# Quantising weights and scaling y on ScalarE instead of VectorE, with the biases added elsewhere

## The chip, the cores and the metric

The kernel runs on the 8 cores of one Trainium2 chip. Each core takes one of the 8 sequences (4096 tokens of 1024 features) and does the whole layer for it; the cores don't talk to each other. The metric is the device time of the slowest core in microseconds.

A core has TensorE (PE, the matmuls), VectorE (DVE), ScalarE (ACT), GpSimd (POOL) and SyncE (SP, which here only starts DMAs). Each engine runs its own instructions in order, and they wait for each other on semaphores.

## What is computed

The reference, cut to what matters:

```python
def _ternary(w):
    scale = jnp.maximum(jnp.mean(jnp.abs(w)), 1e-08)
    return jnp.clip(jnp.round(w / scale), -1.0, 1.0)

def attn(x):                       # x is already layer-normed once
    normed = layernorm(x) * ln_g + ln_b
    h = silu(normed @ W_hidden + b_hidden)
    v, gate = h[..., :2048], h[..., 2048:]
    qk = silu(normed @ W_qk + b_qk)
    q, k = qk * os_gamma[0] + os_beta[0], qk * os_gamma[1] + os_beta[1]
    attn = softmax(einsum('bid,biD->bdD', q, k) / seq_len)
    out = v * sum(attn, -1)[:, None, :] * gate
    return out @ W_out + b_out + x

def ffn(x):
    h = gelu(x @ _ternary(W1).T + b1)
    return h @ _ternary(W2).T + b2

x = x + attn(layernorm(x))
x = x + ffn(layernorm(x))          # the argument is y below
```

W1 is 4096 x 1024, W2 is 1024 x 4096. Both are made ternary inside the kernel, in 64 pieces of 128 x 1024.

## The kernel before

The program is written out engine by engine; each `@block` function is the queue of one engine, and its order is the order of the code.

**Stages.** Stage 1 normalises x, transposes it and makes qk (matmuls L919). Stage 2 makes the 2048 x 2048 product of q and k (L933) and its softmax. Stage 3 makes the attention output, stage 4 is the FFN. The change touches stage 3, the border to stage 4, and one step inside stage 4.

**Stage 3** goes through 8 groups g of 512 tokens. In each group 16 steps k = 16g + j make a column block of v and one of the gate: two chains of 8 matmuls (L985) into PSUM banks (2k + h) % 4, two silus with a bias column on ScalarE (`silu(k)`, L849) into a ring of four k, and a product of the two on DVE (`gated(k)`, L663) into `a_sb`. TensorE may write the banks of k once silu has read those of k - 2. Then L1011 multiplies the 16 blocks of `a_sb` with W_out, for each of the group's 4 tiles t of 128 tokens in two halves m of 16 matmuls; its first chain waits for each block of `a_sb` in turn, and each chain for the addition of the chain four before it (`s_x1`).

Around L1011 a tile goes this way. SP reloads x into one of three buffers `xr` (`reload_x`, L374). DVE scales it (`residual`, L668: x times `ra` plus `rb`). GpSimd adds the output bias (`add_bout`, L468). DVE adds the two halves from PSUM (`second_norm`, L678), takes mean and variance (L524, L527) and adds epsilon (`pin`, L682). GpSimd raises that to the power -1/2 (L490). DVE makes y (`second_scale`, L689) in one of two buffers `ybuf`. GpSimd stores y (L495), adds the FFN's second bias to x1 (L496) and stores x1 (L499). The buffer `xr` comes free for the tile three later when x1 is stored.

**Weights** are handled beside this. `SUM_AT` spreads the 64 absolute sums (ScalarE, L864) over k = 16 to 61. After k = 65 a tiny matmul (L995) gives the means. `QUANT_AT` spreads the 64 pieces over k = 66 to 121, 64 pieces in 56 k. A piece is loaded by SP into one of three buffers `quantst` (`load_quant`, L362; piece i + 3 when piece i is done, `s_q2`). DVE quantises it in two passes: `is_lt` against -scale/2 into `wtmp` (L700), then `is_gt` against scale/2 minus `wtmp` into fp8 (L712). Four pieces make a block a: two of W1, which stay, and two of W2 in one of two buffers `w2blk`. GpSimd makes five sums of a W2 block (`sums_of_w2`, L477), SP stores block and sums (`store_w2`, L368), and the second pass over block a waits until block a - 2 is summed and stored. In DVE's queue `quantise(i)` stands behind `gated(k)` of its k, and in front of `gated(k + 1)`.

**Stage 4** goes through 8 groups again: 256 matmuls L1028 (y transposed, from `nt4`, times W1), gelu on ScalarE (L887), sums of h on DVE (L771), 224 matmuls L1049 (seven products instead of eight for each pair of tiles), and additions onto x1 (DVE, L785), which SP reloads into a ring of four buffers `xo`. The transposing loads of y come from ScalarE's queue, one of 512 tokens a group (`load_yt`, L875); the first two stand behind the last silu.

## Time and profile before

| | us |
|---|---|
| two runs timed | 2105.97 and 2420.11 (median 2263.04) |
| the profiled execution | 2105.01 |
| its span on the slowest core | 2103.5 |
| TensorE busy | 2012.9 |
| DVE, ScalarE, GpSimd busy | 1033.4, 629.1, 540.2 |

Times of single rows are microseconds from the start of the span of the slowest core (core 3). The eight cores lie between 2096.4 and 2103.5 us. Busy times of TensorE are modelled from pipelined matmuls.

### The profile page before, as it was taken

How to read it: one execution, taken by the hardware profiler on the slowest of the kernel's cores; microseconds unless marked ns; L12 is line 12 of the kernel's file. 1: busy time of each engine (PE TensorE's matmuls, PEld its weight loads, DVE VectorE, ACT ScalarE, POOL GpSimd, SP SyncE). 2: the span in 40 equal slices, each digit the busy share in tenths (PEclk: the TensorE clock that was granted, in tenths of full speed). 3: DMA queues.
4: the chain of work that ended last, by engine and by line, in shares of the span. 5: the costliest groups of instructions: out<-in, count | busy, mean ns of one | idle time of the engine just before them, and what ended most of it. 6: DMA issues, size and time to landing. Idle time of an engine off the chain costs nothing.

```text
span 2103.5 us, 27936 instructions; the slowest of 8 cores (2096.4 to 2103.5 us)
## 1 busy us (share of the span) xinstructions
PE 2012.9 (96%) x9658; PEld 942.2 (45%) x9658; DVE 1033.4 (49%) x1454; ACT 629.1 (30%) x979; POOL 540.2 (26%) x461
## 2 busy tenths in 40 slices
PE   3999999999899999999988999999999999999999
PEld 1444444555544444444433444444444444444444
DVE  4488823357844415387979783323232323231313
ACT  1566621112335373331303123030303030303030
POOL 4677730000004314256566654000000000000000
PEclk9999999999999999999989999999999999999999
DMA  9223212232168576254646457112121212120201
GB/s 195 88 91 112 101 61 41 41 61 61 41 228 288 181 261 205 71 192 168 197 163 197 155 145 247 47 41 61 41 61 41 61 41 67 34 71 31 75 26 41
DMA packets 98936, 227.37 MB, mean 108 GB/s; under 512 B 41072, under 2 KB 49392, under 8 KB 96496
## 3 DMA queue, kind: packets, MB, share of 16 engines
q1 hardware_dynamic: 48960, 169.89, 24.2%
q0 software_dynamic: 15232, 45.10, 7.9%
q10 hardware_dynamic: 34608, 10.60, 3.1%
q8 instruction: 81, 1.33, 0.2%
q14 instruction: 55, 0.45, 0.1%
HBM read 172.08 MB, written 57.67 MB: 109 GB/s over the span
## 4 chain that ended last, share of the span: by engine, by line
PE 81%; DVE 8%; DMA 5%; issue 4%; POOL 1%; ACT 0%; DVEq 0%; POOLq 0%; SPq 0%; ACTq 0%
PE psum L1028 21%; PE psum L1049 18%; PE psum L985 12%; PE psum L919 10%; PE psum L933 10%; PE psum L1011 8%; DVE nrow L700 2%; DMA qk<-wout 2%; DMA qk<-w 1%; DMA wa<-wqk 1%; DVE qk L712 1%; DVE gb L689 1%; POOL xs L496 1%; DVE qk L642 1%; DVE qk L645 1%
## 5 line engine op out<-in xcount | busy, mean ns | idle before, releaser
L985 PE MATMUL psum<-nt,qk 128*128 128x512 bf16 x2048 | 447.0, 381 | 6.1 <-ACT brep L849 3.4
L1028 PE MATMUL psum<-nt,qk 128*128 128x512 bf16 x2048 | 443.3, 379 | 0.0
L887 ACT ACTIVATE wa<-psum,pp 128x512 bf16<-128x512 f32 x256 | 175.9, 688 | 602.1 <-PE psum L1028 602.1
L985 PEld LDWEIGHTS psum<-nt,qk 128*128 128x128 bf16 x2048 | 200.9, 98 | 249.8 <-issue 11.2
L1028 PEld LDWEIGHTS psum<-nt,qk 128*128 128x128 fp8e4 x2048 | 200.4, 98 | 241.6
L849 ACT ACTIVATE brep<-psum,pp 128x512 bf16<-128x512 f32 x248 | 169.6, 687 | 427.1 <-PE psum L985 407.3
L771 DVE TENSOR_TENSOR qk<-wa 128x512 bf16<-128x512 bf16 x256 | 88.7, 418 | 352.5 <-ACT wa L887 352.5
L1011 PE MATMUL psum<-wa,qk 128*128 128x512 bf16 x1024 | 230.8, 387 | 31.1 <-DVE qk L663 30.6
L919 PE MATMUL psum<-wa,nt 128*128 128x512 bf16 x1024 | 233.0, 386 | 18.5 <-DMA wa<-wqk 9.1
L933 PE MATMUL psum<-qk 128*128 128x512 bf16 (+3 forms) x1280 | 241.7, 351 | 0.9 <-ACT qk L812 0.9
L1049 PE MATMUL psum<-qk 128*128 128x512 fp8e4 x1024 | 223.6, 379 | 0.0
L785 DVE TENSOR_TENSOR xs<-xs,psum 128x512 f32<-128x512 f32 x144 | 94.5, 684 | 199.7 <-PE psum L1049 199.7
L933 PEld LDWEIGHTS psum<-qk 128*128 128x128 bf16 x1280 | 125.8, 99 | 113.0 <-issue 5.2
L1011 PEld LDWEIGHTS psum<-wa,qk 128*128 128x128 bf16 x1024 | 101.6, 99 | 159.0 <-issue 43.5
L456 POOL TENSOR_TENSOR csum<-csum,qk 128x512 f32<-128x512 f32 x124 | 151.7, 1224 | 65.8 <-ACT qk L812 61.1
L919 PEld LDWEIGHTS psum<-wa,nt 128*128 128x128 bf16 x1024 | 99.8, 99 | 137.4 <-issue 27.9
L1049 PEld LDWEIGHTS psum<-qk 128*128 128x128 bf16 x1024 | 100.2, 98 | 120.8
L663 DVE TENSOR_TENSOR qk<-brep 128x512 bf16<-128x512 bf16 x124 | 71.4, 580 | 121.5 <-ACT brep L849 121.4
L468 POOL TENSOR_TENSOR xs<-xs,qk 128x1024 f32<-128x1024 f32 x32 | 76.2, 2381 | 203.4 <-DVE xs L668 203.4
L1049 PE MATMUL psum<-qk,wa 128*128 128x512 fp8e4 x512 | 113.1, 379 | 0.0
L812 ACT ACTIVATE qk<-psum 128x512 bf16<-128x512 f32 x128 | 76.4, 597 | 97.0 <-PE psum L919 96.8
L689 DVE TENSOR_SCALAR gb<-xs,mv,rs 128x1024 bf16<-128x1024 f32 x32 | 69.3, 2167 | 41.6 <-POOL rs L490 41.6
...
## 6 DMA issues: line engine op xcount, KB each, us to landing
...
```

Of the source, the lines that this page charges most:

```text
L456: g.tensor_tensor(out=dst, in0=dst, in1=src, op=ALU.add).then_inc(s_cs, 1)
L689: v.tensor_scalar(out=ybuf[t % 2], in0=xr[t % 3], scalar1=mv[:, 2 * t:2 * t + 1], scalar2=rs[:, t:t + 1], op0=ALU.subtract, op1=ALU.mult). ...
L771: v.tensor_tensor(out=dst.rearrange("p (j m) -> p j m", m=128), in0=hblock(c0, pair, 4 * q, 4 * q + 4), in1=hblock(c1, pair, 4 * q, 4 * q ...
L785: v.tensor_tensor(out=x1, in0=x1, in1=bank(4 + (7 * pair + m) % 4), op=ALU.add if sign > 0 else ALU.subtract).then_inc(s_o, 1)
L849: a.activation(out=vg(k, h), in_=bank((2 * k + h) % 4), func=AF.Silu, bias=bhid_pp[:, 16 * h + j:16 * h + j + 1]).then_inc(s_vg, 1)
L887: a.activation(out=h_sb[j], in_=bank(k % 4), func=AF.Gelu, bias=fb1_pp[:, j:j + 1]).then_inc(s_h, 1)
L919: mm = p.matmul(bank(k % PRJ_BANKS), nt4[:, (t // 4) % 2, c, (t % 4) * 128:(t % 4 + 1) * 128], wqk_sb[c][:, n * 512:(n + 1) * 512], start= ...
L933: mm = p.matmul(bank(k % 4, (b1 - b0) * 128), qk4[:, i, t, :], blocks(b0, b1, t), start=(t == 0), stop=(t == NT - 1))
L985: mm = p.matmul(bank((2 * k + h) % 4), whid_sb[c][:, (16 * h + j) * 128:(16 * h + j + 1) * 128], nt4[:, g % 2, c, :], start=(c == 0), stop ...
L1011: mm = p.matmul(bank(4 + m % 4), a_sb[j][:, (t % 4) * 128:(t % 4 + 1) * 128], wout_sb[j][:, n * 512:(n + 1) * 512], start=(j == 0), stop=( ...
L1028: mm = p.matmul(bank(k % 4), w1q_sb[c][:, j * 128:(j + 1) * 128], nt4[:, g % 2, c, :], start=(c == 0), stop=(c == 7))
L1049: mm = p.matmul(bank(4 + n % 4), left, w2c[:, j, w, :], start=(j == 0), stop=(j == 15))
```

## The change

- **y** is made by ScalarE: `Identity` with scale `rs` and bias `ra` = -mean x `rs`. GpSimd makes that bias, one column, after the power. For tiles 4g to 4g + 2 the pass stands in ScalarE's queue ahead of the next group's first silu, for the fourth tile behind that group's second silu; the last four stand behind the last silu.
- **Biases:** the output bias comes in with the residual (one operation with two inputs on DVE), `rb` with the addition from PSUM. The FFN's second bias is loaded later, to another place, and added by GpSimd to x1 in stage 4, after its reload and ahead of DVE's additions.
- **Transposing loads:** those of the first 1024 tokens come from SP, as eight of one tile each, four among the steps of group 7 and four behind it. The others stay on ScalarE.
- **Quantising:** DVE clips a piece in place to +-1.4 scale (min, max). ScalarE then makes two passes: times 1/scale plus 1.5 x 2^23, in place, and minus that number into fp8. Its passes for the pieces of k - 1 stand behind `silu(k)`, at k = 15 of a group those of k too. The waits for GpSimd's sums and SP's stores of block a - 2 move with the second pass. GpSimd's sums of a group's blocks all stand ahead of that group's first power.

The diff, cut to its core:

```diff
         a_sb = [qk[:, 49152 + j * 512:49152 + (j + 1) * 512] for j in range(16)]
-        boutrow, fb2row = work[:, 4096:5120], work[:, 5120:6144]
+        boutrow, fb2row = work[:, 4096:5120], brep[:, 1024:2048]
...
-    sp.dma_start(out=fb2row, in_=fb2_d.partition_broadcast(128)).then_inc(s_rows, 16)
...
+    def load_yt(t):
+        sp.wait_ge(s_yst[t % 2], 16 * (t // 2 + 1))
+        sp.wait_ge(s_hid, 32 * (7 + t // 4))
+        sp.dma_start_transpose(
+            out=nt4[:, t // 4, :, (t % 4) * 128:(t % 4 + 1) * 128],
+            in_=rows(y_h, t)).then_inc(s_yt[t // 4], 16)
...
                     store_w2(i // 4 - 1)
+            if g == 7 and j in (1, 5, 9, 13):
+                load_yt(j // 4)
...
     store_w2(15)
+    for t in range(4, 8):
+        load_yt(t)
...
     sp.wait_ge(s_a, 128)
+    sp.dma_start(out=fb2row, in_=fb2_d.partition_broadcast(128)).then_inc(s_rows, 16)
...
-    def add_bout(t):
-        g.wait_ge(s_r1, t + 1)
-        g.tensor_tensor(out=xr[t % 3], in0=xr[t % 3], in1=boutrow, op=ALU.add
-                        ).then_inc(s_r2, 1)
...
-    g.wait_ge(s_rows, 32)
-    add_bout(0)
...
             for a in range(16):
-                if 4 * t + 8 <= QUANT_AT[4 * a + 3] < 4 * t + 16:
+                if 4 * t <= QUANT_AT[4 * a + 3] < 4 * t + 16:
...
         g.tensor_tensor(out=rs[:, t:t + 1], in0=pin[:, t % 4:t % 4 + 1],
-                        in1=half[:, 0:1], op=ALU.pow).then_inc(s_pow3, 1)
-        if t % 4 < 3:
-            add_bout(t + 1)
+                        in1=half[:, 0:1], op=ALU.pow).then_inc(s_pw, 1)
+        g.wait_ge(s_pw, t + 1)
+        g.tensor_tensor(out=ra[:, t:t + 1], in0=pin[:, 4 + t % 4:5 + t % 4],
+                        in1=rs[:, t:t + 1], op=ALU.mult).then_inc(s_pow3, 1)
...
         g.dma_start(out=rows(y_h, t), in_=ybuf[t % 2]).then_inc(s_yst[t % 2], 16)
-        g.tensor_tensor(out=xr[t % 3], in0=xr[t % 3], in1=fb2row, op=ALU.add
-                        ).then_inc(s_x1b, 1)
-        g.wait_ge(s_x1b, t + 1)
         g.dma_start(out=rows(x1_h, t), in_=xr[t % 3]).then_inc(s_xst[t % 3], 16)
-        if t % 4 == 3 and t + 1 < NT:
-            for a in range(16):
-                if 4 * t + 4 <= QUANT_AT[4 * a + 3] < 4 * t + 12:
-                    sums_of_w2(a)
-            add_bout(t + 1)
...
+    g.wait_ge(s_rows, 32)
+    for t in range(NT):
+        g.wait_ge(s_xo[t % 4], 16 * (t // 4 + 1))
+        g.tensor_tensor(out=xo[t % 4], in0=xo[t % 4], in1=fb2row, op=ALU.add
+                        ).then_inc(s_x1b, 1)
...
+    v.memset(magic[:, 0:1], MAGIC).then_inc(s_magic, 1)
+    v.memset(magic[:, 1:2], -MAGIC).then_inc(s_magic, 1)
...
         v.wait_ge(s_xr[t % 3], 16 * (t // 3 + 1))
-        v.wait_ge(s_rab, 2)
-        v.tensor_scalar(out=xr[t % 3], in0=xr[t % 3], scalar1=ra[:, t:t + 1],
-                        scalar2=rb[:, t:t + 1], op0=ALU.mult, op1=ALU.add
-                        ).then_inc(s_r1, 1)
+        if t == 0:
+            v.wait_ge(s_rab, 2)
+            v.wait_ge(s_rows, 16)
+        v.scalar_tensor_tensor(out=xr[t % 3], in0=xr[t % 3], scalar=ra[:, t:t + 1],
+                               in1=boutrow, op0=ALU.mult, op1=ALU.add
+                               ).then_inc(s_r1, 1)
...
             v.wait_ge(s_po, m + 1)
-            v.wait_ge(s_r2, t + 1)
-            v.tensor_add(x1[:, n * 512:(n + 1) * 512], bank(4 + m % 4),
-                         x1[:, n * 512:(n + 1) * 512]).then_inc(s_x1, 1)
+            v.wait_ge(s_r1, t + 1)
+            v.scalar_tensor_tensor(out=x1[:, n * 512:(n + 1) * 512],
+                                   in0=bank(4 + m % 4), scalar=rb[:, t:t + 1],
+                                   in1=x1[:, n * 512:(n + 1) * 512],
+                                   op0=ALU.add, op1=ALU.add).then_inc(s_x1, 1)
...
         stats(x1, t, s_bn3, s_mv3)
+        if t >= 4:
+            v.wait_ge(s_pow3, t - 3)
         v.tensor_scalar(out=pin[:, t % 4:t % 4 + 1], in0=mv[:, 2 * t + 1:2 * t + 2],
-                        scalar1=EPS, scalar2=None, op0=ALU.add).then_inc(s_pin3, 1)
-    def second_scale(t):
-        v.wait_ge(s_pow3, t + 1)
-        if t >= 2:
-            v.wait_ge(s_yst[t % 2], 16 * (t // 2))
-        v.tensor_scalar(out=ybuf[t % 2], in0=xr[t % 3], scalar1=mv[:, 2 * t:2 * t + 1],
-                        scalar2=rs[:, t:t + 1], op0=ALU.subtract, op1=ALU.mult
-                        ).then_inc(s_y, 1)
+                        scalar1=EPS, scalar2=None, op0=ALU.add)
+        v.tensor_scalar(out=pin[:, 4 + t % 4:5 + t % 4], in0=mv[:, 2 * t:2 * t + 1],
+                        scalar1=-1.0, scalar2=None, op0=ALU.mult).then_inc(s_pin3, 1)
...
-        q = QUANT[i]
-        m = q // 32
+        m = QUANT[i] // 32
         v.wait_ge(s_ldq[i % 3], 16 * (i // 3 + 1))
-        if i >= 1:
-            v.wait_ge(s_q2, i)
-        v.tensor_scalar(out=wtmp, in0=quantst[i % 3], scalar1=wmean[:, 4 + m:5 + m],
-                        scalar2=None, op0=ALU.is_lt).then_inc(s_q1, 1)
-        v.wait_ge(s_q1, i + 1)
-        if q < 32:
-            dst = w1q_sb[q // 4][:, (q % 4) * 1024:(q % 4 + 1) * 1024]
-        else:
-            a = q % 16
...
-        v.scalar_tensor_tensor(out=dst, in0=quantst[i % 3], scalar=wmean[:, 2 + m:3 + m],
-                               in1=wtmp, op0=ALU.is_gt, op1=ALU.subtract,
-                               saturate=False
-                               ).then_inc(s_q2, 1)
+        v.tensor_scalar(out=quantst[i % 3], in0=quantst[i % 3],
+                        scalar1=wmean[:, 2 + m:3 + m], scalar2=wmean[:, 4 + m:5 + m],
+                        op0=ALU.min, op1=ALU.max).then_inc(s_q1, 1)
...
                 v.wait_ge(s_mean, 1)
-                v.tensor_scalar(out=wmean[:, 2:4], in0=wmean[:, 6:8], scalar1=0.5,
+                v.tensor_scalar(out=wmean[:, 2:4], in0=wmean[:, 6:8], scalar1=1.4,
                                 scalar2=None, op0=ALU.mult).then_inc(s_mean, 1)
-                v.tensor_scalar(out=wmean[:, 4:6], in0=wmean[:, 6:8], scalar1=-0.5,
+                v.tensor_scalar(out=wmean[:, 4:6], in0=wmean[:, 6:8], scalar1=-1.4,
                                 scalar2=None, op0=ALU.mult).then_inc(s_mean, 1)
-                v.wait_ge(s_mean, 3)
+                v.reciprocal(wmean[:, 8:10], wmean[:, 6:8]).then_inc(s_mean, 1)
+                v.wait_ge(s_mean, 4)
...
                 residual(t + 1)
-            second_scale(t)
...
                 v.wait_ge(s_po, 64)
-                v.wait_ge(s_x1b, NT)
+                v.wait_ge(s_x1, 2 * NT)
...
                     t = 2 * pair + c // 2
-                    v.wait_ge(s_xo[t % 4], 16 * (t // 4 + 1))
+                    v.wait_ge(s_x1b, t + 1)
...
     expo(15)
+    def quantise(i):
+        q = QUANT[i]
+        m = q // 32
+        a.wait_ge(s_q1, i + 1)
+        if i == 0:
+            a.wait_ge(s_magic, 2)
+        a.activation(out=quantst[i % 3], in_=quantst[i % 3], func=AF.Identity,
+                     scale=wmean[:, 8 + m:9 + m], bias=magic[:, 0:1]
+                     ).then_inc(s_q3, 1)
+        a.wait_ge(s_q3, i + 1)
+        if q < 32:
+            dst = w1q_sb[q // 4][:, (q % 4) * 1024:(q % 4 + 1) * 1024]
+        else:
+            w = q % 16
+            if w >= 2:
+                a.wait_ge(s_w2c, 5 * (w - 1))
+                a.wait_ge(s_w2st[w % 2], 48 * (w // 2))
+            h = (q - 32) // 16
+            dst = w2blk[w % 2][:, h * 1024:(h + 1) * 1024]
+        a.activation(out=dst, in_=quantst[i % 3], func=AF.Identity,
+                     bias=magic[:, 1:2], saturate=False).then_inc(s_q2, 1)
+    def second_scale(t):
+        a.wait_ge(s_pow3, t + 1)
+        if t >= 2:
+            a.wait_ge(s_yst[t % 2], 16 * (t // 2))
+        a.activation(out=ybuf[t % 2], in_=xr[t % 3], func=AF.Identity,
+                     scale=rs[:, t:t + 1], bias=ra[:, t:t + 1]).then_inc(s_y, 1)
     for k in range(4, 128):
+        if k % 16 == 0:
+            for t in range(k // 4 - 4, k // 4 - 1):
+                second_scale(t)
+        if k % 16 == 2 and k > 16:
+            second_scale(k // 16 * 4 - 1)
...
+        for i in pieces_at(QUANT_AT, k - 1) if k % 16 else []:
+            quantise(i)
+        for i in pieces_at(QUANT_AT, k) if k % 16 == 15 else []:
+            quantise(i)
...
+    for t in range(28, 32):
+        second_scale(t)
...
             a.wait_ge(s_yst[i], 16 * 2 * (g + 1))
-        if g < 2:
-            a.wait_ge(s_hid, 32 * (7 + g))
-        else:
-            a.wait_ge(s_f1, 32 * (g - 1))
+        a.wait_ge(s_f1, 32 * (g - 1))
...
-    load_yt(0)
-    load_yt(1)
...
     for g in range(8):
-        p.wait_ge(s_yt[g % 2], 16 * (g // 2 + 1))
+        p.wait_ge(s_yt[g % 2], 16 * (g // 2 + 4))
...
             k, j = 32 * g + n, n // 2 + 16 * (n % 2)
```

## Rows read from the trace of the kernel before

**Rows 1.** The page: TensorE's share, and the costliest groups (busy, mean ns, idle before).

```profile
PE 2012.9 (96%) x9658; PEld 942.2 (45%) x9658; DVE 1033.4 (49%) x1454; ACT 629.1 (30%) x979; POOL 540.2 (26%) x461
...
L1028 PE MATMUL psum<-nt,qk 128*128 128x512 bf16 x2048 | 443.3, 379 | 0.0
...
L849 ACT ACTIVATE brep<-psum,pp 128x512 bf16<-128x512 f32 x248 | 169.6, 687 | 427.1 <-PE psum L985 407.3
...
L1011 PE MATMUL psum<-wa,qk 128*128 128x512 bf16 x1024 | 230.8, 387 | 31.1 <-DVE qk L663 30.6
```

**Rows 2.** TensorE's instructions in order of time, stage 3 (start, duration, what, idle before).

```profile
868.91 27.79 PE L1011 MATMUL psum<-wa,qk 128*128 128x512 bf16 x128
896.54 7.07 PE L985 MATMUL psum<-nt,qk 128*128 128x512 bf16 x32
...
988.97 55.42 PE L985 MATMUL psum<-nt,qk 128*128 128x512 bf16 x256
...
1063.30 27.48 PE L1011 MATMUL psum<-wa,qk 128*128 128x512 bf16 x113 [7.73 <-DVE qk L663]
1090.61 55.42 PE L985 MATMUL psum<-nt,qk 128*128 128x512 bf16 x256
...
1187.68 55.42 PE L985 MATMUL psum<-nt,qk 128*128 128x512 bf16 x256
1242.93 27.79 PE L1011 MATMUL psum<-wa,qk 128*128 128x512 bf16 x128
1270.56 4.70 PE L1028 MATMUL psum<-nt,qk 128*128 128x512 bf16 x21
```

**Rows 3.** DVE in order of time: tile chain, then passes of quantising.

```profile
878.83 0.81 DVE L668 TENSOR_SCALAR xs<-xs,ra,rb 128x1024 f32<-128x1024 f32 x1
880.24 2.69 DVE L689 TENSOR_SCALAR gb<-xs,mv,rs 128x1024 bf16<-128x1024 f32 x1 [0.60 <-POOL rs L490]
...
888.34 2.69 DVE L689 TENSOR_SCALAR gb<-xs,mv,rs 128x1024 bf16<-128x1024 f32 x1 [1.30 <-POOL rs L490]
...
914.11 0.76 DVE L700 TENSOR_SCALAR nrow<-qk,wmean 128x1024 bf16<-128x1024 f32 x1
914.97 1.28 DVE L712 SCALAR_TENSOR_TENSOR qk<-qk,wmean,nrow 128x1024 fp8e4<-128x1024 f32 x1
...
1059.99 1.93 DVE L712 SCALAR_TENSOR_TENSOR qk<-qk,wmean,nrow 128x1024 fp8e4<-128x1024 f32 x1
```

**Rows 4.** Windows: stretch, length, busy per engine, granted clock, DMA share, GB/s.

```profile
1050.00:1100.00 50.00, 38.19 (x160) 16.40 (x161) 37.90 (x46) 3.25 (x5) 28.49 (x21) 0.83 0.51 171
```

**Rows 5.** GpSimd in order of time, groups 3 and 4.

```profile
878.95 1.11 POOL L490 TENSOR_TENSOR rs<-pin,half 128x1 f32<-128x1 f32 x1 [29.51 <-DVE pin L682]
...
884.12 2.37 POOL L496 TENSOR_TENSOR xs<-xs,qk 128x1024 f32<-128x1024 f32 x1
...
887.60 0.57 POOL L490 TENSOR_TENSOR rs<-pin,half 128x1 f32<-128x1 f32 x1
...
938.29 8.35 POOL L477 TENSOR_TENSOR csum<-csum 128x512 fp8e4<-128x512 fp8e4 x5
```

**Rows 6.** ScalarE in order of time: stage 1, group 2, start of stage 4.

```profile
201.06 0.60 ACT L812 ACTIVATE qk<-psum 128x512 bf16<-128x512 f32 x1 [0.40 <-PE psum L919]
201.79 0.59 ACT L805 COPY psum<-brep 128x512 f32<-128x512 f32 x1
...
735.08 1.05 ACT L864 ACTIVATE qk<-qk 128x1024 f32<-128x1024 f32 x1
736.02 0.19 ACT L864 ACTIVATION_READ_ACCUMULATOR qk<-qk 128x1 f32 x1
...
1272.58 1.28 ACT L887 ACT_TABLE_LOAD   x1 [28.70 <-PE psum L1028]
```

**Rows 7.** Line L362, loads of pieces by SP (64): issue to landing.

```profile
DMA to landing us min/median/max: 3.1/4.4/14.1
```

**Rows 8.** Line L875, transposing loads: issue ns min/median/max, first and last start.

```profile
L875 ACTq DMA_TRANSPOSE nt<-y_h x8: 4687/5688/6170, 1243.4 to 1947.8; - x8
```

More of the change, by code:

```diff
@@ L133, in pieces_at @@
     return [i for i in range(64) if table[i] == k]
+MAGIC = 1.5 * 2.0 ** 23
 def build_nc():
@@ L186, in build_nc @@
         half = sbuf("half", [128, 2], F32)
+        magic = sbuf("magic", [128, 2], F32)
         ra = sbuf("ra", [128, 32], F32)
@@ L195, in build_nc @@
         w2b = sbuf("w2b", [128, 2048], F8)
-        wmean = sbuf("wmean", [128, 8], F32)
+        wmean = sbuf("wmean", [128, 10], F32)
         psum = stk.enter_context(nc.psum_tensor("psum", [128, 4096], F32))
@@ L225, in build_nc @@
         ybuf = [gb.bitcast(BF16)[:, r * 1024:(r + 1) * 1024] for r in range(2)]
-        wtmp = nrow[:]
         quantst = stage + [gb[:, 1024:2048]]
@@ L282, in build_nc @@
         s_hid, s_vg, s_a, s_po = sem("hid"), sem("vg"), sem("a"), sem("po")
+        s_pw = sem("pw")
         s_r1, s_r2, s_x1 = sem("r1"), sem("r2"), sem("x1")
@@ L288, in build_nc @@
         s_q1, s_q2, s_w2c, s_w2st = sem("q1"), sem("q2"), sem("w2c"), sems("w2st", 2)
-        s_hs = sem("hs")
+        s_hs, s_magic, s_q3 = sem("hs"), sem("magic"), sem("q3")
         s_w2, s_yt, s_f1, s_h, s_f2, s_o = (sem("ldw2"), sems("ldyt", 2), sem("f1"), sem("h"),
```

5 lines of the change are left out of this document (removed).

## The prediction

> **What bounds the kernel now.** I read the page first: TensorE is busy 96% of the span, so time can be won only where it waits or runs at a lower clock. The costliest groups say where: the FFN line L1028 has no idle time, the output projection L1011 has 31.1 us, 30.6 of it until DVE's gate product L663 [rows 1]. Next I read TensorE in order of time [rows 2]. One group of 512 tokens is 256 matmuls of L985, then 128 of L1011. Group 7 starts at 1187.68 and ends at 1270.56: 82.88 us, 55.25 of projection (3.45 for each of 16 k) and 27.63 of output projection (0.216 a matmul), without a wait. Groups 4 to 6 run from 896.54 to 1187.68, 291.14 us, where 3 x 82.88 = 248.64 would do. **The whole loss is 42.5 us**: 9.55 in group 4, 18.76 in group 5, 14.19 in group 6 (differences of the starts 896.54, 988.97, 1090.61, 1187.68, each less 82.88).
>
> The rows of DVE say why [rows 3]. Each piece to quantise costs it two passes, 0.76 and 1.28 us undisturbed, and the group's last gate products stand behind them; with GpSimd at work the second pass alone takes 1.93 (1059.99). The y pass L689 takes 2.69 beside GpSimd's 1024-wide adds. What of the 42.5 is not L663 is a wait for the mean in group 4 and clock: from 1050 to 1100 us 0.83 was granted, a mix of the 1.2 and 2.4 GHz levels [rows 4], and behind the wait of 7.73 us the next 113 matmuls took 27.48 us, where 113 x 0.216 is 24.4 [rows 2].
>
> **What the change removes.** (a) DVE's two passes become one clip, two cheap operations on 1024 fp32. Nearest is the residual L668, 0.81 us [rows 3]. Per k DVE then has 64/56 x 0.81 = 0.9 us of clips and a gate product, of TensorE's 3.45. (b) GpSimd's two adds per tile, 2.37 us each [rows 5], leave this stage, and DVE no longer waits for GpSimd's power. DVE's tile chain is 8.1 us (880.24 to 888.34), above the 6.9 that TensorE takes for a tile. Less the y pass 2.69 and the wait 1.30, plus 0.47 to 1.12 for a two-input residual (as L712, 1.28 to 1.93, for 0.81) and a second small operation of 0.15, it is 4.7 to 5.4: below. All 42.5 us come free if nothing else is late, and **2105.0 - 42.5 = 2062.5 us is the floor**, as these edits touch no other wait of TensorE.
>
> **What ScalarE gets.** No row shows Identity on 1024 columns. Nearest is Abs: 128x1024 fp32, 1.05 us, of which the next instruction overlaps 0.10 [rows 6]. Silu with a bias column takes 0.69 (L849 in rows 1), without one 0.60 [rows 6], so an operand per partition costs 0.09. Pass one has two: 1.05 + 0.18 = 1.23. Pass two waits for it; a ScalarE instruction that waits for its predecessor starts 0.13 after its end (201.06 + 0.60 to 201.79). Pass two has one operand: 1.14, less 0.10 of overlap. **One piece: 1.23 + 0.13 + 1.04 = 2.40 us.** Bounds: 2.1 if operands cost nothing, 2.63 if nothing overlaps and a gap follows each pass. A silu that is ready takes 0.69 - 0.10 = 0.59, a pair 1.18; a y pass 1.13.
>
> For k = 66 to 121 ScalarE then has 1.18 + 64/56 x 2.40 = 3.92 us per k against TensorE's 3.45: **ScalarE becomes the bound there.** PSUM's four banks hide a lag of two k in mid-group, but L1011's first block needs all 16 gate products, so there the lag shows. By group, from its start:
> - Group 5: the second silu pair ends at 7.5 us; then a y pass 1.13, 14 silu pairs 16.5, and the 16 pieces of k = 80 to 93 (each runs one k late) 38.4. Sum 63.5, with the last gate product 64.2. TensorE would be there at 55.25 + 15 x 0.216 = 58.5. Excess 5.7.
> - Group 6: also 16 pieces (k = 96 to 109), 5.7.
> - Group 4: the pair of k = 67 ends at 14.4; 14 pieces 33.6, 12 pairs 14.2, product 0.7: 62.9. Excess 4.4.
> - Group 7: 11 pieces, the last after the pair of k = 122: 7.5 + 1.13 + 9 x 1.18 + 11 x 2.40 = 45.6 against 11 x 3.45 + 0.6 = 38.6; the banks give back about 5. Excess 2, and the lag is gone before L1011.
> - Clock: behind the wait of 7.73 it cost 3.1; mine are shorter and scattered, so 0.9 in each late group, 2.7.
>
> **Waits that ScalarE's queue takes over.** Behind each stand the next silus, and TensorE behind those. The y passes of tiles 0 to 2 of a group stand ahead of the next group's first silu. The third tile leaves TensorE 20.7 us into L1011; DVE 3.1, power and product 1.11 + 0.57 [rows 5], gaps and y 1.6 make 27.1, and the first silu is due at 27.6 + 1.7: hidden by 2 us. Pass two waits until GpSimd's sums of the block before last are stored: five sums took 8.35 us [rows 5], the store goes out three pieces (10.3 us) after their inputs, and is needed some 12 us later, against a landing of 4.4 for loads [rows 7]: hidden. SP's reload of a group's fourth tile waits for the first tile's store, now behind y on ScalarE and in group 4 behind a late sum: it lands some 86 us into the group, where DVE wants it at 84. Only DVE waits; TensorE needs that add 55 us later.
>
> **FFN start.** y of tile 31 stands ahead of the first gelu. L1011's second block of a tile ends at 868.91 + 32 x 0.216 = 875.8 and the power starts at 878.95 [rows 2, 5]: 3.1, a second small operation 0.15, power 1.11, product 0.57, gaps 0.3, y 1.23: 6.4; then the table load 1.28 [rows 6] and a gelu 0.69: 8.4 us. Four free banks last 4 x 1.73 = 6.9. Excess 1.5.
>
> **Moves that I cost at nothing.** Transposing loads on SP: eight of a quarter of the size of those whose issue took 5.69 us [rows 8], so 1.4 each if it scales. Two stand between loads of pieces in group 7, which run three pieces ahead; uncovered, 2.8. The FFN bias added on GpSimd in the last stage: per pair of tiles store, load and two adds, 4.4 + 4.4 + 4.7, within the ring's slack, as a pair takes TensorE 112 x 0.216 = 24.2. The constants are a few columns.
>
> **Sum.** 2062.5 + 4.4 + 5.7 + 5.7 + 2 + 2.7 + 1.5 = 2084.5, say **2084 us**, 1.0% under the profiled 2105.0 (span 2103.5 and 1.5 around it). Of the two runs timed, one took 2105.97 and agrees; the median of 2263.04 is the mean with one of 2420.11, which these rows don't describe. With pieces at 2.1 the excesses are 0.2, 0.9, 0.9, some 0.5 and the FFN start: 2066. At 2.63, with 14 to 16 pieces x 0.23 more in three groups, 2 in group 7 and twice the clock loss: 2084 + 10.6 + 2 + 2.7 = 2099.
>
> A rule speaks against the whole move. The Trainium skill (ScalarE: Activation LUTs, Rules for kernel authors) gives minimum, maximum, add and multiply to VectorE rather than ScalarE. By that rule the time lies at the dear end, the third rival.
>
> **Rivals.**
> 1. ScalarE keeps up (operands free, 2.1 us per piece): 2066. For it: ScalarE overlaps neighbours. Against: the 0.09 between the two silus. Chance 0.2.
> 2. The loads end on the path, and the kernel is slower. A piece's buffer comes free only after ScalarE's second pass, and silus behind a late piece hold TensorE. From that end to the start of pass one three pieces later there are 2 x 2.40 + 2.625 x 1.18 = 7.9 us; issue, clip and signals take 1.3, so it decides from a landing time of 6.6 us. The median was 4.4, the longest 14.1 [rows 7]. At 8 each ring of three loses 1.4: 21 x 1.4 = 29 us, 2113; at 9 us, 2134. Chance 0.08.
> 3. ScalarE is dearer, 2.63 or a little more: 2099. Against it: the overlap seen behind Abs. Chance 0.14.
> 4. Identity and silu need different tables: 2 x 1.28 us [rows 6] in each of 56 k, 143 us, less ScalarE's slack: about 2220. Against: Abs runs between silus with no load. Chance 0.03. By the Trainium skill (ScalarE: Activation LUTs, Table sets) identity is in every set, which also speaks against it.
>
> **How the numbers follow.** The forecast, ScalarE as a mild bound, has 0.55. The range 2063 to 2108 holds it, rivals 1 and 3 and the mild end of rival 2, and leaves out about 0.12. A measurement here tells some 2% from no change; faster by that needs less than 2063, at the floor: 0.04. Slower by 2% needs 2147, rival 4 or the worst of rival 2: 0.05. Within 2%: 0.91.
>
> **What will show it.** L1011's wait for L663 falls from 30.6 to 5 to 12 us with ScalarE behind it; groups 4 to 6 last 87 to 90 us; ScalarE is busy over nine tenths of their projections, DVE under half; the passes take 1.23 and 1.14; no table load stands between 900 and 1270 us; the FFN starts with a gap of 1 to 2 us. I am wrong if DVE's clip waits for DMA, if L985 waits long for silu in mid-group, or if a wait of GpSimd or SP that I called hidden reaches TensorE.

## Result and the profile after

The changed kernel took 2109.66 us (median of 43 runs, 2089.23 to 2457.81), the kernel before 2125.56 (42 runs, 2104.80 to 2460.44). The ratio of the two is **0.9923, 95% interval 0.9898 to 0.9949**: a gain of 0.8%, within the 2% that counts as no change. The forecast was 2084 us, 1.0% less, in a range of 2063 to 2108: the median lies 1.7 us above the range.

Runs that the lower clock of a whole die made over 1% longer (here those above 2180 us) are left out of every comparison. The others fall on **two times in both kernels**. Before: 17 runs at 2104.8 to 2110.9 (their median 2107.9) and 16 at 2124.5 to 2134.5 (2127.6). After: 17 at 2089.2 to 2096.2 (2092.0) and 16 at 2106.9 to 2112.7 (2110.8). The change gains 15.9 us between the lower times and 16.8 between the upper ones; the median of all its runs falls in the upper one. In each upper run of after one pair of neighbouring cores (0 and 1, 2 and 3, 4 and 5, or 6 and 7; twice two pairs) has a mean clock of 0.972 to 0.982 and takes some 20 us more, while the other cores end as in the lower runs. Of before's upper runs only the times are on record, not the cores.

The profiled execution of after (2108.30 us) is one of the upper ones. Spans and mean granted clocks of its cores:

```profile
core 3: 2089.5 us, clock 0.993
...
core 6: 2105.1 us, clock 0.977
core 7: 2106.6 us, clock 0.981
```

The six other cores take 2079.4 to 2089.5 us. Cores 6 and 7 lose their time where nothing was changed, at the border of stages 2 and 3: groups 0 and 1 of core 7 take 26.5 and 9.9 us over 82.88, those of core 3 take 16.8 and 0.0. One window of core 7 and then of core 3 (length, busy per engine, granted clock, DMA share, GB/s), and core 7's output projections of groups 0 and 1 in TensorE's order of time:

```profile
655.00:720.00 65.00, 65.00 (x256) 27.25 (x255) 10.04 (x22) 43.43 (x74) 2.41 (x5) 0.84 0.67 201
```

```profile
655.00:720.00 65.00, 65.00 (x303) 29.45 (x301) 15.23 (x32) 43.30 (x73) 3.96 (x6) 1.00 0.71 229
```

```profile
621.86 33.78 PE L1046 MATMUL psum<-wa,qk 128*128 128x512 bf16 x128
...
720.65 27.79 PE L1046 MATMUL psum<-wa,qk 128*128 128x512 bf16 x128
```

From 655 to 720 us both are busy all the time; at a granted clock of 0.84 core 7 gets through 256 matmuls, core 3 at 1.00 through 303. The 0.84 is a mean over two stretches: in every window of 10 us from 582 to 702 us core 7 has 0.81, and from 720 on 1.00. At 0.81 it takes 33.78 us for the 128 matmuls that take 27.79 at 1.00, and from 655 to 711 us each matmul starts 0.26 us after the one before; so this is a steady value between the two levels of 1.2 and 2.4 GHz and not a mix of them.

For the change itself I use core 3, the core of the rows of before. Its span is 2089.5 instead of 2103.5. The page, costliest groups, against [rows 1] (the page is that of core 7; lines moved: L985 to L1020, L1011 to L1046, L1028 to L1063, L849 to L846, L663 to L676):

```profile
PE 2031.8 (96%) x9658; PEld 944.1 (45%) x9658; DVE 874.0 (41%) x1393; ACT 802.2 (38%) x1139; POOL 460.5 (22%) x461
...
L1020 PE MATMUL psum<-nt,qk 128*128 128x512 bf16 x2048 | 471.6, 393 | 14.4 <-ACT brep L846 14.1
L1063 PE MATMUL psum<-nt,qk 128*128 128x512 bf16 x2048 | 443.5, 379 | 0.7 <-ACT wa L922 0.7
...
L1046 PE MATMUL psum<-wa,qk 128*128 128x512 bf16 x1024 | 230.5, 388 | 8.5 <-DVE qk L676 8.5
```

DVE lost 159 us of work and ScalarE gained 173. On this page TensorE's wait for gate products fell from 30.6 to 8.5 us, and its wait for silus is 14.1. On core 3, in groups 4 to 7 alone, the two waits are 7.9 and 11.7 us; before had 30.6 and none there. TensorE in order of time on core 3, against [rows 2]:

```profile
896.36 7.07 PE L1020 MATMUL psum<-nt,qk 128*128 128x512 bf16 x32
...
943.75 10.89 PE L1020 MATMUL psum<-nt,qk 128*128 128x512 bf16 x48 [2.20 <-ACT brep L846]
...
983.56 13.98 PE L1020 MATMUL psum<-nt,qk 128*128 128x512 bf16 x64
...
1025.49 18.97 PE L1020 MATMUL psum<-nt,qk 128*128 128x512 bf16 x80 [2.29 <-ACT brep L846]
...
1050.63 24.55 PE L1046 MATMUL psum<-wa,qk 128*128 128x512 bf16 x113 [2.94 <-DVE qk L676]
1075.02 20.88 PE L1020 MATMUL psum<-nt,qk 128*128 128x512 bf16 x96
...
1143.47 26.24 PE L1046 MATMUL psum<-wa,qk 128*128 128x512 bf16 x113 [3.25 <-DVE qk L676]
1169.55 24.34 PE L1020 MATMUL psum<-nt,qk 128*128 128x512 bf16 x112
...
1255.72 7.07 PE L1063 MATMUL psum<-nt,qk 128*128 128x512 bf16 x32
1263.48 36.85 PE L1063 MATMUL psum<-nt,qk 128*128 128x512 bf16 x170 [0.69 <-ACT wa L922]
```

Groups 4 to 7 start at 896.36, 983.56, 1075.02 and 1169.55 and end at 1255.72. Less 82.88 each that is an **excess of 4.32, 8.58, 11.65 and 3.29, in all 27.8 us**, where before had 42.5. The eight cores lie between 23.6 and 29.7, before between 41.4 and 45.6. This excess (groups 4 to 7, less 4 x 82.88 = 331.52) is the measure of every experiment below.

ScalarE's steps are as worked out. In order of time (group 5): two pieces, a y pass, a pair of silus.

```profile
991.32 1.23 ACT L864 ACTIVATE qk<-qk,magic,wmean 128x1024 f32<-128x1024 f32 x1
992.64 1.15 ACT L877 ACTIVATE qk<-qk,magic 128x1024 fp8e4<-128x1024 f32 x1
993.69 1.23 ACT L864 ACTIVATE gb<-gb,magic,wmean 128x1024 f32<-128x1024 f32 x1
...
996.07 1.23 ACT L884 ACTIVATE gb<-xs,ra,rs 128x1024 bf16<-128x1024 f32 x1
997.20 1.24 ACT L846 ACTIVATE brep<-psum,pp 128x512 bf16<-128x512 f32 x2
998.34 1.23 ACT L864 ACTIVATE qk<-qk,magic,wmean 128x1024 f32<-128x1024 f32 x1
999.78 1.15 ACT L877 ACTIVATE w2b<-qk,magic 128x1024 fp8e4<-128x1024 f32 x1 [0.20 <-ACT qk L864]
```

From start to start a piece takes 993.69 - 991.32 = 2.37 us, and 0.1 more where the second pass has the waits of a W2 block; the y pass takes 1.13, the pair of silus 1.14. No table is loaded between 900 us and the first gelu.

What came on top stands in DVE's queue, here the ends of the projection in group 5 and the middle of group 6, and GpSimd beside the latter:

```profile
1047.84 1.42 DVE L710 TENSOR_SCALAR qk<-qk,wmean 128x1024 f32<-128x1024 f32 x1 [2.72 <-DMA qk<-w]
1049.18 1.31 DVE L676 TENSOR_TENSOR qk<-brep 128x512 bf16<-128x512 bf16 x1
...
1082.98 0.42 DVE L676 TENSOR_TENSOR qk<-brep 128x512 bf16<-128x512 bf16 x1 [2.23 <-ACT brep L846]
...
1087.74 6.05 DVE L676 TENSOR_TENSOR qk<-brep 128x512 bf16<-128x512 bf16 x1 [3.61 <-ACT brep L846]
```

```profile
1088.19 5.30 POOL L488 TENSOR_TENSOR csum<-w2b 128x512 fp8e4<-128x512 fp8e4 x5
```

In group 5 the last gate product stands behind a clip that waited 2.72 us for its piece. In group 6 one gate product took 6.05 us instead of 0.42, beside GpSimd's five sums.

### The profile page after: what moved, and what is told of

It is laid out like the page before. It is cut to its first block, busy times and chain, and to the rows that moved or that the text cites. A ratio compares the mean times of both kernels' runs of the same rounds, so it can differ in the third digit from the quotient of the medians.

```text
span 2106.6 us, 28051 instructions; the slowest of 8 cores (2079.4 to 2106.6 us)
## 1 busy us (share of the span) xinstructions
PE 2031.8 (96%) x9658; PEld 944.1 (45%) x9658; DVE 874.0 (41%) x1393; ACT 802.2 (38%) x1139; POOL 460.5 (22%) x461
## 4 chain that ended last, share of the span: by engine, by line
PE 86%; ACT 4%; DVE 4%; DMA 3%; issue 3%; POOL 0%; DVEq 0%; ACTq 0%; SPq 0%; POOLq 0%
PE psum L1063 21%; PE psum L1084 18%; PE psum L1020 15%; PE psum L1046 10%; PE psum L954 10%; PE psum L968 10%; ACT brep L846 2%; ACT qk L864 1%; DMA wa<-wqk 1%; DMA qk<-w 1%; DVE qk L658 1%; DVE qk L655 1%; DVE sm L661 1%; PE psum L943 1%; ACT gb L864 1%
## 5 line engine op out<-in xcount | busy, mean ns | idle before, releaser
L1020 PE MATMUL psum<-nt,qk 128*128 128x512 bf16 x2048 | 471.6, 393 | 14.4 <-ACT brep L846 14.1
L1063 PE MATMUL psum<-nt,qk 128*128 128x512 bf16 x2048 | 443.5, 379 | 0.7 <-ACT wa L922 0.7
L1020 PEld LDWEIGHTS psum<-nt,qk 128*128 128x128 bf16 x2048 | 203.9, 100 | 279.8 <-issue 99.5
L1063 PEld LDWEIGHTS psum<-nt,qk 128*128 128x128 fp8e4 x2048 | 200.3, 98 | 242.5 <-issue 1.2
L768 DVE TENSOR_TENSOR qk<-wa 128x512 bf16<-128x512 bf16 x256 | 93.5, 439 | 353.6 <-ACT wa L922 353.6
L1046 PE MATMUL psum<-wa,qk 128*128 128x512 bf16 x1024 | 230.5, 388 | 8.5 <-DVE qk L676 8.5
L846 ACT ACTIVATE brep<-psum,pp 128x512 bf16<-128x512 f32 x248 | 163.0, 680 | 111.5 <-PE psum L1020 107.9
L522 POOL TENSOR_TENSOR xs<-xs,brep 128x1024 f32<-128x1024 f32 x24 | 56.2, 2354 | 649.0 <-DMA xs<-x_h 649.0
L676 DVE TENSOR_TENSOR qk<-brep 128x512 bf16<-128x512 bf16 x124 | 69.2, 559 | 265.9 <-ACT brep L846 265.8
L1046 PEld LDWEIGHTS psum<-wa,qk 128*128 128x128 bf16 x1024 | 102.0, 100 | 135.6 <-issue 31.9
L499 POOL TENSOR_TENSOR rs<-pin,half 128x1 f32<-128x1 f32 x32 | 37.5, 1172 | 400.4 <-DVE pin L703 400.3
```

Source lines behind the costliest of these rows:

```text
L768: v.tensor_tensor(out=dst.rearrange("p (j m) -> p j m", m=128), in0=hblock(c0, pair, 4 * q, 4 * q + 4), in1=hblock(c1, pair, 4 * q, 4 * q ...
L846: a.activation(out=vg(k, h), in_=bank((2 * k + h) % 4), func=AF.Silu, bias=bhid_pp[:, 16 * h + j:16 * h + j + 1]).then_inc(s_vg, 1)
L1020: mm = p.matmul(bank((2 * k + h) % 4), whid_sb[c][:, (16 * h + j) * 128:(16 * h + j + 1) * 128], nt4[:, g % 2, c, :], start=(c == 0), stop ...
L1046: mm = p.matmul(bank(4 + m % 4), a_sb[j][:, (t % 4) * 128:(t % 4 + 1) * 128], wout_sb[j][:, n * 512:(n + 1) * 512], start=(j == 0), stop=( ...
L1063: mm = p.matmul(bank(k % 4), w1q_sb[c][:, j * 128:(j + 1) * 128], nt4[:, g % 2, c, :], start=(c == 0), stop=(c == 7))
```

## Experiments

One table first: the ratio to the kernel before, and the lowest and highest excess of groups 4 to 7 among the eight cores of the profiled execution.

| kernel | ratio, 95% | excess, us |
|---|---|---|
| before | 1 | 41.4 to 45.6 |
| the change | 0.9923 (0.9898 to 0.9949) | 23.6 to 29.7 |
| y, biases, loads of y; no quantising | 0.9892 (0.9875 to 0.9909) | 21.1 to 23.6 |
| quantising alone | 0.9978 (0.9967 to 0.9988) | 36.8 to 42.9 |
| the change, table of e3 | 0.9841 (0.9817 to 0.9865) | 8.7 to 10.2 |
| the change, four buffers | 0.9895 (0.9868 to 0.9921) | 22.2 to 24.0 |
| the change, no sums of W2 | 0.9896 (0.9870 to 0.9922) | 19.1 to 23.1 |
| the change, table aligned | 0.9821 (0.9801 to 0.9841) | 4.5 to 6.8 |
| the same, four buffers | (two runs, no ratio) | 4.7 to 7.9 |
| y, biases, loads of y, table aligned | **0.9793 (0.9770 to 0.9817)** | **0.9 to 1.0** |
| before, table aligned | 0.9993 (0.9968 to 1.0017) | 27.4 to 47.9 |
| the same, loads of y moved | 0.9937 (0.9909 to 0.9966) | 27.6 to 31.5 |

**The kernel before again**, unchanged.

> The kernel before, unchanged, run as an experiment to see single cores in many executions. The changed kernel falls on two times, about 2091 and about 2110; in the upper one a pair of cores runs below the granted clock of the others between 540 and 720 us, where the change did nothing. Theory: the kernel before has the same two times, about 2107 and 2127, with a pair of neighbouring cores some 20 us longer in the upper one, so that the 2105 that the prediction started from was its lower time. Rival: the change brought the pair's loss; then all undisturbed executions here lie within 5 us of 2107 and no pair stands out.

Measured: 2108.9 to 2113.0 us, ratio 0.9997 (0.9985 to 1.0010). All 19 compared runs of it on this chip, those of the kernel before among them, are at 2107.9 to 2113.0, and in its profile no pair of cores stands out. So the upper time didn't show here; but the rival, that the change brings it, doesn't fit the 16 upper runs of before in the result. It comes with the chip or the occasion; which of the two wasn't tested.

**y, biases and loads of y without the quantising.** DVE keeps its two passes:

```diff
-        v.tensor_scalar(out=quantst[i % 3], in0=quantst[i % 3], ... op0=ALU.min, op1=ALU.max)
+        v.tensor_scalar(out=wtmp, in0=quantst[i % 3], ... op0=ALU.is_lt)
+        v.scalar_tensor_tensor(out=dst, ... op0=ALU.is_gt, op1=ALU.subtract)
-        (ScalarE: quantise(i))
```

> The changed kernel with quantising put back on DVE in two passes; y on ScalarE, biases, transposing loads stay. Measure: groups 4 to 7 on an undisturbed core, 331.5 us without waits, 374.0 before, 359.4 changed. Theory that GpSimd's adds and the y pass made DVE late: a piece costs DVE 2.2 to 2.8, 3.0 to 3.7 us per k with the gate product against 3.45, so excess falls to 5 to 25 us, total 2070 to 2090, at least as good as the whole change. Rival, that two passes on DVE are the loss by themselves: excess 35 or more, total about 2100, and the move of quantising to ScalarE is what gained.

Measured: 2084.4 to 2089.0 us, below the 2089 to 2096 of the whole change. The loss that is left has the old form; TensorE and DVE in group 5:

```profile
1052.14 26.66 PE L1036 MATMUL psum<-wa,qk 128*128 128x512 bf16 x113 [7.17 <-DVE qk L677]
```

```profile
1045.30 1.93 DVE L726 SCALAR_TENSOR_TENSOR qk<-gb,wmean,nrow 128x1024 fp8e4<-128x1024 f32 x1
1047.33 1.39 DVE L714 TENSOR_SCALAR nrow<-qk,wmean 128x1024 bf16<-128x1024 f32 x1
1048.83 1.93 DVE L726 SCALAR_TENSOR_TENSOR qk<-qk,wmean,nrow 128x1024 fp8e4<-128x1024 f32 x1
1050.68 1.31 DVE L677 TENSOR_TENSOR qk<-brep 128x512 bf16<-128x512 bf16 x1
```

Two pieces due at once stand ahead of the last gate product, beside GpSimd's sums, which make it 1.31 instead of 0.42. So the gain of the change is that of y, the biases and the loads (with the place of GpSimd's sums; which of these does it wasn't separated), and with them the quantising on ScalarE adds nothing.

**Quantising alone.** The kernel before, with the clip on DVE and the two passes on ScalarE:

```diff
-        (DVE: is_lt into wtmp, is_gt minus wtmp into dst)
+        v.tensor_scalar(out=quantst[i % 3], in0=quantst[i % 3], ... op0=ALU.min, op1=ALU.max)
+        (ScalarE: quantise(i) behind silu(k) as in the change)
```

> The kernel before with only quantising changed (clip on DVE, two passes on ScalarE); y stays on DVE, biases on GpSimd, transposing loads on ScalarE. Theory that ScalarE's 2.40 us a piece set the changed kernel's groups: groups 4 to 7 last 355 to 365 us as in the changed kernel (no y pass on ScalarE: up to 3 less), plus 3 for the mean's wait in group 4; total 2086 to 2096. Rival, that DVE's tile chain of 8.1 us was most of the loss: 370 us or more, total 2100 to 2105.

Measured: 2103.0 to 2106.5 us, a gain of 0.2%: the rival came, not my theory. Its waits are those of the change and more; TensorE in group 5, and ScalarE at its start:

```profile
1001.66 26.47 PE L1004 MATMUL psum<-nt,qk 128*128 128x512 bf16 x112 [5.41 <-ACT brep L840]
...
1053.20 26.24 PE L1030 MATMUL psum<-wa,qk 128*128 128x512 bf16 x113 [2.91 <-DVE qk L669]
```

```profile
995.41 1.24 ACT L858 ACTIVATE qk<-qk,magic,wmean 128x1024 f32<-128x1024 f32 x1 [5.27 <-DVE qk L703]
```

DVE is through with the last group's tiles only at 994.2 us, 12 us after group 5 began (982.28). ScalarE waits 5.27 us for a clip behind them, the next silus stand behind that pass, and TensorE waits 5.41. DVE's two passes were thus not what had to go: without them the tile chain still makes DVE late, now through ScalarE, and ScalarE's own lag comes on top.

**Another table of due times.** The change with

```diff
-QUANT_AT = [66 + i * 56 // 64 for i in range(64)]
+QUANT_AT = (list(range(66, 78)) + [79] * 3 + list(range(80, 94)) + [95] * 3
+            + list(range(96, 110)) + [111] * 3 + list(range(112, 127)))
```

One piece a k, none at j = 14, three at j = 15, where they stand behind the last gate product.

> The changed kernel with another table of when pieces are quantised: one per k up to k = 13 of a group and three at its k = 15 (group 4: twelve and three; group 7: fifteen), where ScalarE works on them during the output projection. Theory that ScalarE's lag at the end of a group is the excess: from group start 7.5 + 1.1 + 14 x (1.14 + 2.42) = 58.4 against 58.5, so the excess of groups 4 to 7 falls from 27.8 to 3 to 10 us, total 2068 to 2075. Rival, that late loads and GpSimd's hold on DVE are the excess: it stays above 18 us, total 2082 or more.

Measured: 2076.0 to 2076.6 us, and an excess of 8.7 to 10.2. The same work on the same engines, 17 us less. What is left is mostly group 5, 7.28 of 9.94 on core 3: there a gate product takes 6.05 us again, beside five sums of GpSimd. It isn't the number of pieces: groups 5 and 6 both have 17, and group 6 loses 1.13.

**Four buffers for pieces** instead of three:

```diff
-        quantst = stage + [gb[:, 1024:2048]]
+        quantst = stage + [gb[:, 1024:2048], work[:, 5120:6144]]
-                    elif i >= 3:
-                        sp.wait_ge(s_q2, i - 2)
+                    elif i >= 4:
+                        sp.wait_ge(s_q2, i - 3)
```

> The changed kernel with four buffers for pieces instead of three (the fourth lies where the FFN's second bias lay before), so each load starts one piece earlier. DVE's clip waited 27.8 us for loads in groups 4 to 7 of the changed kernel, and group 5's last gate product stood behind such a clip. Theory that loads cost little beside ScalarE's lag: excess of groups 4 to 7 falls from 27.8 by 1 to 5, total 2086 to 2090. Rival, that late loads are a main part: it falls by 10 or more, total below 2082.

Measured: 2086.4 and 2089.2 us; no clip waits for a load any more, and the excess is 22.2 to 24.0 instead of 23.6 to 29.7 (in group 5 of core 3 6.12 instead of 8.58). A third run took 2115.4, with cores 6 and 7 at clocks of 0.977 and 0.976, like the pair in the result. Late loads were a part of the loss, a small one.

**No sums of W2 blocks.** GpSimd sets one column of each sum to zero instead; the sums, and what the FFN makes of them, are left out.

```diff
-        g.tensor_tensor(out=w2sum[a % 2][:, n * 512:(n + 1) * 512], in0=blk[c0], in1=blk[c1], ...)
+        g.memset(w2sum[a % 2][:, n:n + 1], 0.0)
```

> The changed kernel without GpSimd's five sums of each W2 block (five one-column fills stand in their place, so the FFN's sum products lack their weights). DVE's gate product took 6.05 us beside one such run of sums, and ScalarE waited 3.4 for the clip behind it. Theory: the sums cost group 6 some 3.5 us and 1 to 2 in each other group, 5 to 8 in all, total 2083 to 2087. Rival, that they cost nothing as ScalarE is late anyway: excess within 2 of 27.8, total 2089 to 2092.

Measured: 2086.9 and 2089.2 us. The product of 6.05 us is 0.42 again. On core 3 groups 4 to 7 take 354.57 us instead of 359.36, and of the 4.8 us won, 3.6 are in group 6 (8.09 instead of 11.65). The other 23 us have nothing to do with GpSimd's sums.

**The table aligned to the groups**, sixteen pieces in each:

```diff
+QUANT_AT = ([66] + list(range(66, 78)) + [79] * 3 + list(range(80, 93)) + [95] * 3
+            + list(range(96, 109)) + [111] * 3 + list(range(112, 128)))
```

> The schedule of the run with 3 pieces at k = 15, now 16 pieces in each group, so that no block of four straddles two groups and no run of sums follows the stores of a group's last tile at once. In that run group 5 still lost 7.3 us, with a gate product of 6.05 us beside such sums. Theory: the long product goes, group 5 loses 1 to 2, groups 4 to 7 have 4 to 7 us of excess, total 2069 to 2074. Rival, that it comes from the loads after the stores: group 5 stays above 5, total 2075 to 2078.

Measured: 2070.5 to 2073.6 us. On core 3 the excess by group is 4.39, 1.15, 0.13 and 1.13. Group 4, in TensorE's order of time and DVE's:

```profile
956.95 26.24 PE L1047 MATMUL psum<-wa,qk 128*128 128x512 bf16 x113 [2.18 <-DVE qk L677]
```

```profile
955.61 1.19 DVE L677 TENSOR_TENSOR qk<-brep 128x512 bf16<-128x512 bf16 x1 [2.15 <-ACT brep L847]
```

The product waits for its silu, that is for ScalarE, which is still late by a little here: 2.18 us of wait, and 26.24 us for 113 matmuls instead of 24.4.

**The same with four buffers**, the table and the ring of four together:

```diff
+QUANT_AT = (as in the run before)
+        quantst = stage + [gb[:, 1024:2048], work[:, 5120:6144]]
```

> Both: the aligned schedule and four buffers. Theory that ScalarE has no lag left and loads no part: within 2 us of the aligned schedule alone, total 2068 to 2073. Rival, that a late load still ends a group: 3 to 5 us less than the aligned schedule alone.

Measured: 2072.0 and 2073.8 us, excess 4.7 to 7.9: nothing more. With the table aligned the loads aren't late.

**The changed kernel again**, unaltered, on another chip.

> The changed kernel again, unaltered, on the chip of the run that follows. Theory that the upper of its two times (2107 to 2113) belongs to the occasion and not to the change: undisturbed runs near 2089 to 2093 where the kernel before shows only its lower time (2105 to 2111), and near 2107 to 2113 with one pair of neighbouring cores at a granted clock near 0.977 only where the kernel before too has times near 2125 to 2134 with such a pair. Rival: the change brings its own second time, and it shows 2107 to 2113 while the kernel before stays below 2112. Groups 4 to 7 by both: 355 to 361 us, ratio 0.990 to 0.994.

Measured: 2091.6 to 2095.8 us, ratio 0.9917 (0.9900 to 0.9935), excess 23.6 to 29.4; before took 2110.2 to 2111.9 there. Neither kernel showed its upper time, so it isn't the change that brings it.

**y, biases and loads of y with the aligned table**, quantising left on DVE: the change without its quantising, as above, and the aligned table:

```diff
-        (ScalarE: quantise(i))
+        (DVE: both passes, as in the kernel before)
+QUANT_AT = (sixteen pieces a group, as above)
```

> y by ScalarE and the moved biases, quantising left in two passes on VectorE, and the table of due times that gives each group sixteen pieces with three together at its end. Theory that it is the table and not the engine that counts: VectorE has 16 pieces of two passes of about 1 us (32 us) or, beside GpSimd's sums, 16 of 2.4 (38 us), in a group of 83 us in which its gate work takes some 18, so that its last gate product is ready in time; groups 4 to 7 take 336 to 341 us and the time is 2070 to 2076, ratio 0.980 to 0.985. Rival, that VectorE's passes beside GpSimd's sums delay the gate products whatever the table: groups 4 to 7 take 346 us or more, the time is 2080 or more, ratio 0.986 or more.

Measured: 2067.3 to 2067.6 us, the fastest version, 2.1% under the kernel before. TensorE on core 3:

```profile
970.44 55.42 PE L1011 MATMUL psum<-nt,qk 128*128 128x512 bf16 x256
1025.69 27.79 PE L1037 MATMUL psum<-wa,qk 128*128 128x512 bf16 x128
1053.32 55.42 PE L1011 MATMUL psum<-nt,qk 128*128 128x512 bf16 x256
...
1195.51 24.55 PE L1037 MATMUL psum<-wa,qk 128*128 128x512 bf16 x113 [0.66 <-DVE qk L678]
```

Groups 5 and 6 run without a wait, group 7 has one of 0.66 us, and groups 4 to 7 take 332.5 us on every core. All of the 42.5 us but 1 came free with both passes of every piece still on DVE: the ratio is that of the prediction's floor, 2062.5/2105.0 = 0.980. The expectation had the mechanism and put the groups 4 to 8 us too dear.

**The kernel before with the aligned table** and nothing else:

```diff
-QUANT_AT = [66 + i * 56 // 64 for i in range(64)]
+QUANT_AT = (sixteen pieces a group, as above)
```

> The kernel before with nothing changed but the table of due times (sixteen pieces a group, three together behind its last gate product). Theory that y and the biases are needed too: a tile's chain on VectorE stays at 8.1 us against the 6.9 that TensorE takes, so VectorE leaves the output projection some 5 us late, starts the pieces with three more of 2 us behind it, and has 16 x (2.04 to 2.8 + 0.63) = 43 to 55 us of work in 55 us to catch up: groups 4 to 7 take 340 to 352 us, the time is 2077 to 2090, ratio 0.985 to 0.992. Rival, that the table alone is enough: groups 4 to 7 take 332 to 337 us, the time is 2068 to 2076, ratio 0.984 or less, as with y and the biases moved. Third, that the due times do nothing without them: groups 4 to 7 take 366 us or more, ratio 0.997 or more.

Measured: ratio 0.9993 (2102.2 to 2112.4 us, and one run of 2123.1 with cores 6 and 7 at 0.969), as if nothing had been done, but not for the reason of the third theory. On core 3 groups 4 to 6 lose 18.8 us instead of 42.5, and group 7, which lost nothing, 29.1 (10.3 to 25.3 on the other cores). In its order of time, TensorE, DVE and ScalarE's DMA queue, and the DMA issues from 1215 to 1255 us (KB, median us to landing):

```profile
1251.88 26.23 PE L1012 MATMUL psum<-wa,qk 128*128 128x512 bf16 x113 [18.91 <-DVE qk L664]
```

```profile
1249.11 0.75 DVE L701 TENSOR_SCALAR nrow<-gb,wmean 128x1024 bf16<-128x1024 f32 x1 [16.88 <-DMA gb<-w]
```

```profile
1221.66 18.41 ACTq L876 DMA_TRANSPOSE nt<-y_h  x1
```

```profile
gb<-w SPq DMA_DIRECT2D x1, 512.0 KB, 25.6
...
nt<-y_h ACTq DMA_TRANSPOSE x2, 23.9
```

The last pieces now are due at the end of group 7. ScalarE issues the two transposing loads of y behind its last silu, at 1221.7 us, and a piece's load, issued at 1223.3, lands after 25.6 us instead of some 4.

**The same with the loads of y from SP**, as the change has them:

```diff
+            if g == 7 and j in (1, 5, 9, 13):
+                load_yt(j // 4)
+    for t in range(4, 8):
+        load_yt(t)
-    load_yt(0)
-    load_yt(1)
```

> The kernel before with the table of due times of the aligned runs and with the first transposing loads of y moved to SP in eight parts, as the change has them; y and the biases stay where they were. Theory that in group 7 of the run without that move the loads of y, issued by ScalarE behind its last silu, held up the last loads of pieces (two loads of pieces landed after up to 25.6 us): without them the wait of some 17 us in group 7 is gone and groups 4 to 7 take 348 to 355 us, ratio 0.986 to 0.993, time 2080 to 2092; what is left of the loss, some 18 us in groups 4 to 6, is the long chain of a tile on VectorE and is not left in the run that also has y and the biases moved. Rival, that the late pieces come from elsewhere (a buffer that comes free late, a store ahead in SP's queue): group 7 still loses 10 us or more and groups 4 to 7 take 358 us or more, ratio 0.996 or more.

Measured: ratio 0.9937, excess 27.6 to 31.5, of it 12.0 to 12.8 in group 7. Groups 4 to 7 take 359 to 363 us, not the 348 to 355 of the theory. Its mechanism was right for the late load: on core 3 the longest landing of a piece in these groups is 6.6 us, no pass of DVE waits over 0.3 for one, and the wait of 17 us is gone. But it was not all of group 7's loss: 12.4 us are left on core 3, with DVE as the cause:

```profile
1220.23 0.46 PE L1019 MATMUL psum<-wa,qk 128*128 128x512 bf16 x1 [4.33 <-DVE qk L676]
1224.10 0.59 PE L1019 MATMUL psum<-wa,qk 128*128 128x512 bf16 x1 [3.41 <-DVE qk L676]
1226.63 26.51 PE L1019 MATMUL psum<-wa,qk 128*128 128x512 bf16 x113 [1.94 <-DVE qk L676]
```

Between this kernel and the fastest one lie y and the biases alone, with the place of GpSimd's sums that goes with them: 27.6 to 31.5 against 0.9 to 1.0. DVE's first gate product of group 5, here and then in the fastest kernel:

```profile
994.81 0.42 DVE L676 TENSOR_TENSOR qk<-brep 128x512 bf16<-128x512 bf16 x1
```

```profile
975.43 0.42 DVE L678 TENSOR_TENSOR qk<-brep 128x512 bf16<-128x512 bf16 x1
```

Group 5 begins at 980.12 and 970.44, so DVE comes out of the tile chain 14.7 us into the group here and 5.0 us in the fastest kernel. It hardly has slack to catch up: from 980 to 1060 us it is busy for 69.5 of 80 us, in the fastest kernel for 64.7.

## Why the prediction was wrong

**The step that failed is the base of the sum**: "1.0% under the profiled 2105.0", with "the median of 2263.04 is the mean with one of 2420.11, which these rows don't describe". I took one of two times as the time of the kernel. Of the runs compared, half take some 19 us more in either kernel, in after with a pair of neighbouring cores at a lower clock. Against the lower time the forecast is a ratio of 2084/2105 = 0.990, at the edge of the interval measured. The range had no term for a second time; two runs timed, far apart, didn't show one, and nothing in the rows bounded it. Its cause stays open: in the one upper run with a profile it lies in the granted clock of 0.81 that cores 6 and 7 have from 551 to 711 us, in the end of stage 2 and the start of stage 3; no experiment was made on it.

**The second term at fault is ScalarE's excess**, 4.4 + 5.7 + 5.7 + 2, with 2.7 for the clock and 1.5 for the FFN start, 22.0 in all. On core 3 of after it is 27.8 and 0.69, 28.5. Those 6.5 us are most of what parts the lower time, 2092.0, from the forecast. The groups 4 to 6 took 87.2, 91.5 and 94.5 us where I wrote 87 to 90; ScalarE was busy 82 to 88% of their projections, not over 90%. Step by step:

- The piece of 2.40 us was 2.37 to 2.49, the pair of silus 1.14 for 1.18, y 1.13 as forecast. The last silu of group 5 was due 63.5 us after the group's start; it ended at 63.95 (1047.51 - 983.56).
- Group 4's 4.4 was 4.32. Group 5's 5.7, 8.58: the last gate product should have followed its silu, but a clip stood ahead of it that waited 2.72 us for its load. This is what I had named as a sign that I am wrong, and priced only as a rival for all 21 turns of the ring. With a fourth buffer it is 6.12.
- Group 6's 5.7 and 0.9 for the clock were 11.65: the product of 6.05 us (not on any row of before), and a clock loss of 1.8 us (113 matmuls in 26.24). Without the sums it is 8.09.
- "PSUM's four banks hide a lag of two k in mid-group": only until they are used up. TensorE waited 11.7 us for silus in groups 4 to 7 of core 3, most of it in the second half of a projection. So a part of the loss lies ahead of the output projection, and I had put all of it into that; by my sum, which counts to the last gate product, that alone doesn't change the excess.
- The FFN start was 0.69 instead of 1.5: y of tile 31 ended at 1261.33, 5.6 us after TensorE had gone on to L1063 (1255.72), not 6.4; the power took 0.56 us for the 1.11 that I had used.

**Right**: no second table (no load between 577.8 and 1261.4 us); the order of stores and loads that I had called hidden, and the FFN's bias in stage 4, brought no wait of TensorE; the rivals' prices (2066 for free operands, 2113 and more for late loads) did not come: loads were late, but cost group 5 some 2.5 us and not 29. The Trainium skill (ScalarE: Activation LUTs, Rules for kernel authors) gives minimum, maximum, add and multiply to VectorE: the runs agree in sign (the move costs 3.5 to 6 us under the aligned table: 4.5 to 6.8 against 0.9 to 1.0) but not in the size of the third rival, 15 us over the forecast.

**Wrong in the reasons**: I read the rows of DVE as two passes in front of the gate products that must go. It was their place. In the kernel before, 64 pieces in 56 k let two fall due at once, some in front of a group's last products, and a tile's chain of 8.1 us, above TensorE's 6.9, left DVE late at each group's start, with hardly any slack to catch up. Both must go: the aligned table without y and the biases leaves 28 to 31 us (with the loads of y moved; 27 to 48 without), y and the biases without the table 21 to 24, both together 1. That it is the chain's length, and not the adds that leave GpSimd or the place of its sums, is read from the traces; the three moved together in every run. The quantising on ScalarE, which I priced as the heart of the change, gained 0.2% alone and took some 0.3% off the gain of the rest under either table (the intervals of the ratios overlap; the excesses at most touch).
